# First token tile loaded, and last one stored, in two halves by two queues

### Which function is being tuned?

```python
x_flat = x.reshape(Bb * Ss, Hh)
gate_out = x_flat @ gate_w.T
up_out = x_flat @ up_w.T
hidden = jax.nn.silu(gate_out) * up_out
out_flat = hidden @ down_w.T
# L1 attn
out = jnp.einsum('bsk,nk->bsn', data, w) + bias
```

### Which lines change?

The first half of tile 0's columns is loaded by SP's queue and the second half by ScalarE's queue, ahead of the parameters. VectorE waits for both. For the last tile SP's queue stores the first half and ScalarE's the second, both after the same signal `out_ready`, and SP waits for both stores.

```diff
@@ sync engine
-            for t in range(TPB):
+            sp.dma_start(X[:, 0, 0:D // 2], x[0][:, 0:D // 2]).then_inc(x_in[0], 16)
+            for t in range(1, TPB):
                 sp.dma_start(X[:, t, :], x[t]).then_inc(x_in[t], 16)
...
             for t in range(NTOK // P):
                 sp.wait_ge(out_ready, t + 1)
-                sp.dma_start(out[t], X[:, t, :]).then_inc(out_done, 16)
+                c = slice(0, D // 2) if t == NTOK // P - 1 else slice(0, D)
+                sp.dma_start(out[t][:, c], X[:, t, c]).then_inc(out_done, 16)
             sp.wait_ge(out_done, 16 * (NTOK // P))
+            sp.wait_ge(last_done, 16)
@@ scalar engine
+            act.dma_start(X[:, 0, D // 2:D], x[0][:, D // 2:D]).then_inc(x0_in, 16)
             act.dma_start(early[:], params).then_inc(prm_in, 16)
...
+            last = NTOK // P - 1
+            act.wait_ge(out_ready, last + 1)
+            act.dma_start(out[last][:, D // 2:D], X[:, last, D // 2:D]).then_inc(last_done, 16)
@@ vector engine
                     if layer == 0:
                         dve.wait_ge(x_in[n], 16)
+                        if n == 0:
+                            dve.wait_ge(x0_in, 16)
                     emit(dve.bn_stats(st[:, t, :], X[:, n, :]))
```

More of the change, by code:

```diff
@@ L406, in two_layers @@
         p_hi, p_lo, z_hi, z_lo = sem("p_hi"), sem("p_lo"), sem("z_hi"), sem("z_lo")
-        out_ready, out_done = sem("out_ready"), sem("out_done")
+        out_ready, out_done, last_done, x0_in = sem("out_ready"), sem("out_done"), sem("last_done"), sem("x0_in")
         down_read = sem("down_read")
```

### What does the profiler show before the change?

How to read it: one execution, slowest core, us unless ns; L and a number is a source line. 1 busy time by engine, 2 the same in 40 slices (tenths; PEclk the granted TensorE clock), 3 DMA queues, 4 the chain that set the end, 5 groups by cost and what they waited for, 6 DMA issues and landing times.

```text
span 298.4 us, 4397 instructions
## 1 busy us (share of the span) xinstructions
PE 288.8 (97%) x1580; PEld 191.9 (64%) x1580; DVE 173.6 (58%) x267; ACT 120.8 (40%) x201; POOL 161.2 (54%) x185
## 2 busy tenths in 40 slices
PE   8798989999999999999999999989999999999995
PEld 6695447565556666565565645646587888788784
DVE  4695984657348684655645447779869621333303
ACT  1537734626532131644436454022066720245500
POOL 3878998254975202355444469510566583067640
PEclk9999999999999999999999999999999999999999
DMA  7994891870000111010111001300020001100003
GB/s 260 285 223 151 128 189 35 126 117 9 0 0 25 48 43 66 0 48 0 37 35 29 0 37 44 98 0 2 0 71 0 3 1 70 72 1 0 2 0 141
DMA packets 11749, 17.86 MB, mean 60 GB/s; under 512 B 848, under 2 KB 6224, under 8 KB 11728
## 3 DMA queue, kind: packets, MB, share of 16 engines
q1 hardware_dynamic: 6624, 12.49, 12.7%
q0 software_dynamic: 4960, 4.98, 10.9%
q10 hardware_dynamic: 144, 0.12, 0.1%
HBM read 20.46 MB, written 2.10 MB: 76 GB/s over the span
## 4 chain that ended last, share of the span: by engine, by line
PE 85%; DVE 9%; POOL 2%; ACT 1%; DMA 1%; issue 1%; DVEq 0%; POOLq 0%
PE bank L705 15%; PE bank L598 14%; PE bank L599 14%; PE bank L566 9%; PE bank L568 8%; PE bank L567 8%; PE bank L664 5%; PE bank L636 3%; PE bank L642 2%; PE bank L627 2%; PE bank L560 1%; PE bank L654 1%; PE bank L655 1%; DVE st L906 1%; DMA X<-in_x 1%; DVE X L1079 1%
## 5 line engine op out<-in xcount | busy, mean ns | idle before, releaser
L1196 POOL TENSOR_TENSOR hidl<-hid,hidh 128x512 f16<-128x512 f32 x28 | 32.6, 1167 | 48.1 <-ACT hidh L771 47.9
L598 PE MATMUL bank<-xh,gatew 128*128 128x512 f16 (+1 forms) x136 | 43.9, 342 | 0.4 <-DVE xl L933 0.3
L598 PE MATMUL bank<-xh,upw 128*128 128x512 f16 (+1 forms) x136 | 43.9, 341 | 0.0
L599 PE MATMUL bank<-xl,gatew 128*128 128x512 f16 (+1 forms) x136 | 43.9, 341 | 0.0
L599 PE MATMUL bank<-xl,upw 128*128 128x512 f16 (+1 forms) x136 | 43.9, 341 | 0.0
L1202 POOL TENSOR_TENSOR actl<-hid,acth 128x512 fp32r<-128x512 f32 (+1 forms) x22 | 28.6, 1305 | 26.2 <-ACT acth L778 26.0
L705 PE MATMUL bank<-downw,hidh 128*128 128x512 f16 x112 | 42.5, 380 | 0.0
L705 PE MATMUL bank<-downw,hidl 128*128 128x512 f16 x112 | 42.5, 379 | 0.0
L1104 POOL TENSOR_TENSOR root<-var,powers 128x4 f32<-128x4 f32 (+1 forms) x25 | 23.5, 942 | 26.1 <-DVE var L967 18.6
L1036 DVE SCALAR_TENSOR_TENSOR hid<-bank,early,silu 128x512 f32<-128x512 f32 x28 | 21.0, 751 | 19.2 <-PE bank L599 18.8
L851 ACT ACTIVATE silu<-bank,early 128x512 f32<-128x512 f32 x28 | 19.2, 686 | 31.9 <-PE bank L599 31.9
(11 more groups left out here) (161 smaller groups left out, 610.2 us busy)
## 6 DMA issues: line engine op xcount, KB each, us to landing
X<-in_x SPq DMA_DIRECT2D x8, 256.0 KB, 5.8
out_x<-X SPq DMA_DIRECT2D x8, 256.0 KB, 2.0
downw<-in_down POOLq DMA_DIRECT2D x2, 896.0 KB, 8.8
stage<-in_v SPq DMA_DIRECT2D x6, 256.0 KB, 2.6
stage<-in_mask SPq DMA_DIRECT2D x4, 256.0 KB, 6.4
gatew<-in_gate POOLq DMA_DIRECT2D x1, 1024.0 KB, 9.0
upw<-in_up POOLq DMA_DIRECT2D x1, 1024.0 KB, 13.8
stage<-in_weight SPq DMA_DIRECT2D x4, 256.0 KB, 2.5
```

The lines of the kernel that those rows point to most:

```text
L598: pe.matmul(bank_of(key)[:, c], w, xh[b][:, k, c], start=(k == 0), stop=False)
L599: mm = pe.matmul(bank_of(key)[:, c], w, xl[b][:, k, c], start=False, stop=(k == KT - 1))
L1196: pool.tensor_tensor(hidl[:, n % FT, :], hid[:, n % UNITS, :], hidh[:, n % FT, :], ALU.subtract).then_inc(hid_lo, 1)
```

### What were the times without the change?

| what | value |
|---|---|
| median of 3 runs | 300.22 us (300.07 to 300.53) |
| the profiled execution's own time | 300.16 us |
| its span, first to last instruction | 298.4 us |
| mean granted TensorE clock | 1.000 |
| TensorE matmul busy | 288.8 us, 97% |
| VectorE / ScalarE / GpSimd busy | 173.6 / 120.8 / 161.2 us |
| chain that ended last, by engine | PE 85%, DVE 9%, POOL 2%, ACT 1%, DMA 1% |

### Faster or slower?

About level: a run takes 0.2% less time than it did.

| what | after |
|---|---|
| median of 13 runs | 299.60 us (299.31 to 299.70); before, in 13 runs beside them, 300.18 us |
| ratio to before | 0.998, 95% interval 0.9972 to 0.9987 |
| the profiled execution's own time, its span | 299.47 us, 297.6 us |
| mean granted TensorE clock | 0.999 |
| TensorE matmul busy | 289.0 us, 97% |

The kernel became 0.58 us faster by the medians: little, but clear of the noise. The profiled execution is 0.69 us shorter than that of before, and its span 0.72 us (298.37 to 297.65 before rounding to the tenths of the tables).

The account below looks back on a forecast made before the run. The prediction took TensorE to bound the kernel's body, with the change acting only on the two ends. Start -0.2 us and end +0.2 sum to about zero, taken as -0.1 for latency hiding: 300.1 us, range 299.6 to 300.6.

Parts of the forecast that it names:

- 0.2 us won at the start: Start: both halves of tile 0 go ahead of the parameters, so it lands 0.2 us sooner.
- the charge for the doubled packets at the start: Start: tile 0 in two halves doubles its packets, costing 0.90 us over 16 engines where a whole tile costs 0.70.
- The parameters' part: Start: tile 0 shares the engines with the parameters, 1.12 us over 16; going ahead of them saves 0.42 us.
- the chain would pass the start's gain on whole: After tile 0's landing: the chain behind it moves whole, by the 0.2 us of the earlier landing.
- the later parameters would cost nothing: Start: parameters land perhaps 0.8 us later, at about 4.9, but are first used near 7.0, so no cost.
- The end's term: Last tile's store: earlier stores already keep the engines busy, so the doubled packets add 0.2 us.
- the 50 that the prediction had estimated: Packet cost in ns for both ends, from a straight line of some 23 ns a packet and 30 ns a KB.

### Why was the prediction wrong?

The forecast was next to no change, 300.1 us, made of 0.2 us won at the start and 0.2 lost at the end. Measured were 299.60 us against 300.18, ratio 0.998 (0.9972 to 0.9987), a gain of 0.58 us clear of the noise and at the very edge of the range (299.6).

**The main cause of the gain: tile 0 lands 0.6 us sooner, mostly because the parameters no longer travel beside it.** The landing took 2.60 us instead of 3.21, the first statistics began at 3.46 instead of 4.04, and TensorE's first long stretch at 17.14 instead of 17.71. With the load split alone the kernel took 299.32 us against 300.16. With tile 0 whole on one queue and only the parameters issued 0.5 us later, tile 0 landed in 2.67 us and the kernel took 299.75 against 300.16. With the two halves kept but the parameters issued first it took 300.54 against 300.02: the second queue without the order costs time. The same shows from the first data packet to the landing: 2.00 to 2.20 us in the three traces where the parameters travel beside the whole tile, 1.37 to 1.66 in the four where they stand behind it. The Trainium skill, in "DMA: Bandwidth & Descriptors", section "Issuing engines are not separate DMA queues", says that DMAs of different issuers share the same 16 engines and that a second issuer saves only issue time; by that rule, these runs agree (2.67 us on one queue, 2.60 on two). One run fits only in part: with the halves made by partitions instead of columns, also ahead of the parameters, the kernel took 299.76 against 300.16, although ScalarE's stop (below) was gone as well. Its first data packet came at 2.06 us instead of 1.74; why is open.

**The step that failed in size: the charge for the doubled packets at the start.** The prediction let tile 0 land only 0.22 us sooner: 0.42 us saved, since the parameters' packets no longer share the engines with it, and 0.2 us given back, since two halves need twice the packets. The landing came 0.61 us sooner. The parameters' part was 0.54 us, by the kernel that only issues them later (3.21 to 2.67). The other part didn't show at all: the two halves landed in 2.60 us, 0.07 sooner than the whole tile and not 0.2 later. So of the 0.39 us that were missing 0.27 lie in the charge for the packets and 0.12 in the parameters' part; each of the three landings is one trace, all with the first data packet at 1.73 or 1.74 us. Why the doubled packets cost nothing here isn't settled. The 16 engines were not full in that stretch (between 2.0 and 2.5 us after the change 51.9% and 25.9% busy for the two queues), so engine time was not the same as time to the landing; that this is the reason is argued and not shown.

That the chain would pass the start's gain on whole was right: 0.58 us at 4 us and 0.57 at 17 us, and still so near 216 us. That the later parameters would cost nothing was right too: they landed at 4.6 us, and nothing on the chain waited for them.

**The step that was missing: one more instruction on ScalarE, some 0.28 us.** Before, ScalarE stood still for 0.39 us ahead of an activation at 220.45; after, the same activation ran without a stop, the root and the normalisation behind it came 0.83 us sooner instead of 0.56, and TensorE's wait for the product dropped from 0.5 to 0.2 us. With one small activation added to ScalarE's start and no transfer changed, the stop went away and the kernel took 299.70 us against 300.02. So a gain of this kind belongs to neither the load nor the store, but to where the program stands in its instruction stream. It isn't chance: the stop is there in all three kernels without an instruction more at ScalarE's start and in none of the five with one. That the stop is a fetch of instructions is inferred: an instruction load followed it, and came 1.2 us earlier with the added instruction. The Trainium skill, in "Runtime: NRT & Kernel Launch", section "Instruction fetch mechanics", says that an engine's instructions are refilled in blocks and that crossing a block boundary is mostly hidden; here, if this was one, it showed, with 0.39 us on ScalarE and about 0.28 at the end.

**The end's term, 0.2 us lost: the sign was right, the size 0.13.** In the traces the way from the last addition to the end is 2.58 us with the split and 2.45 before, and with the store split alone the doubled packets of the last tile took 0.12 us more of the 16 engines. That kernel took 300.33 us against 300.16, ratio 1.0005 (0.9996 to 1.0014), so the medians alone don't resolve it. A 1 KB packet on ScalarE's queue took 42 ns (144 packets in 7.6% of 16 x 5 us), less than the 50 that the prediction had estimated.

The sum by the traces: -0.58 at the start, -0.28 at ScalarE's stop, +0.13 at the end, -0.73 us; the span fell by 0.72. By the medians it is -0.58; the load alone -0.84 and the store alone +0.17 give -0.67, and the rest is within the intervals. Taken alone, the start is worth some -0.84 + 0.32 = -0.52 by the medians, an estimate from two sets of runs.

### What carries over to other kernels?

Where the whole kernel waits for its first tile, issue nothing beside that tile that isn't needed as soon: pushing 112.5 KB of parameters back by 0.5 us won 0.41 us without any split, and issuing half of the tile behind them lost 0.52. Splitting the last store over two queues, with the engines already busy with the stores before it, won nothing here and cost 0.13 us in the trace. A difference of 0.3 us between two programs can be the mere count of instructions on an engine: compare the timelines from front to back, find each place where the offset jumps, and test it by adding one idle instruction. And before a short stretch of one trace is made the cause, look at the same stretch in other kernels with the same transfers: 0.03 MB in one was 0.07 and 0.08 in two others.

### What did the runs show of the hardware that was not expected?

- The time to the first data packet varies between traces of different kernels: 1.73 to 1.75 us in five traces (before, after, the store split alone, the parameters later, the parameters first), 1.92 with one activation more, 2.06 with the split by partitions, 2.28 with the load split alone, all with the first issue at 0.72 to 0.74.
- By 3.0 us SP's queue had moved 89 to 107 packets in the three kernels where the parameters joined the whole tile, and 178 where they came 0.5 us later.
- At the start the tile in two halves of 1 KB packets landed no later than whole in 2 KB packets (2.60 us, 2.67); at the end the halves cost 0.13 us.
- ScalarE stopped for 0.39 to 0.40 us at one place of its stream in the kernel before, with the parameters later and with the store split alone, and not in the five kernels with one more ScalarE instruction at their start.
